# One fused four-layer block: the mean of squares of the norms made from two fp32r products inside a tile of the feed-forward

### Which function is being tuned?

```python
def _rmsnorm(x):
    return x * jax.lax.rsqrt(jnp.mean(x * x, axis=-1, keepdims=True) + EPS)

def _ada_rmsnorm(x, t, gamma_w, beta_w):
    gamma = (t @ gamma_w.T)[:, None, :]
    beta = (t @ beta_w.T)[:, None, :]
    return gamma * _rmsnorm(x) + beta
...
x = x + a_alpha * _attention(_ada_rmsnorm(x, t, attn_gamma_w, attn_beta_w), W_q, W_k, W_v, W_o)
return x + f_alpha * _swiglu(_ada_rmsnorm(x, t, ffn_gamma_w, ffn_beta_w), gate_w, hidden_w, out_w, out_b)
```

### What was edited?

In 11 of the 14 norm chains, those whose mean falls into half steps 5 to 17, the mean is no longer one float32 product. VectorE first rounds the sum of squares to fp32r (`sum_hi`) and then makes the remainder (`sum_lo`). It does both after the scaling of the feed-forward output and before the score maxima. TensorE makes two fp32r products with an fp32r copy of the mean matrix, and takes them between the gate and the value half of the first feed-forward tile instead of ahead of that tile. In half step 17 they stay ahead of the tile. The copy of the matrix is made once.

```diff
+                sum_hi, sum_lo = over(norm0.y15, "sum_hi", [P, T], F32R), over(norm0.y15, "sum_lo", [P, T], F32R, 2048)
+                mean_r = over(ones, "mean_r", [P, P], F32R)
+                n_piece = sem("n_piece")
...
+                pieced = [chain_of_unit[u] for u in range(FF_LAG + 1, UNITS + FF_LAG) if u in chain_of_unit]
...
+                        def sum_pieces(j):
+
+                            at = pieced.index(j) * 2 + 1
+                            dve.wait_ge(n_sum, j + 1)
+                            dve.wait_ge(n_ms, j)
+                            nc.vector.tensor_copy(sum_hi[:], n_y0[:]).then_inc(n_piece, 1)
+                            dve.wait_ge(n_piece, at + 1)
+                            nc.vector.tensor_tensor(sum_lo[:], n_y0[:], sum_hi[:].bitcast(F32), ALU.subtract).then_inc(n_piece, 1)
...
# VectorE, first fill step
+                            if u == 0:
+                                dve.wait_ge(r_psum, CHUNKS * 2)
+                                nc.vector.tensor_copy(mean_r[:], mean1[:]).then_inc(n_piece, 1)
...
# VectorE, joint half step
                             if ff_part(u - 1):
                                 leave_ff(*ff_part(u - 1))
+                            if j in pieced:
+                                sum_pieces(j)
                             if now and u > FF_LAG:
                                 maxima(u, 0)
                                 maxima(u, 1)
...
# TensorE
+                        def mean_of_pieces(j, u):
+
+                            pe.wait_ge(n_piece, pieced.index(j) * 2 + 3)
+                            pe.wait_ge(ysca_ready, min(u - 1, UNITS))
+                            nc.tensor.matmul(r0[:], mean_r[:], sum_hi[:], start=True, stop=False)
+                            nc.tensor.matmul(r0[:], mean_r[:], sum_lo[:], start=False, stop=True).then_inc(n_ms, 1)
+
-                        def gate_value(c, m):
+                        def gate_value(c, m, mean_of=None):
...
                                 mm.then_inc(done, 1)
+                                if off == 0 and mean_of:
+                                    mean_of_pieces(*mean_of)
...
-                            if j is not None and u > FF_LAG:
-                                mean(j, u)
+                            between = (j, u) if j in pieced and not last else None
+                            if j in pieced and last:
+                                mean_of_pieces(j, u)
                             if last:
                                 down_last(last[0])
                             if ff:
                                 c, m = ff[0], ff[1] * 4
-                                gate_value(c, m)
+                                gate_value(c, m, between)
```

### What does the profiler show before the change?

The page is one execution under the profiler, slowest core; times in us unless marked ns, Lnnn a source line. Parts: engine busy times, 40 slices in busy tenths (PEclk is TensorE's granted clock), DMA queues, the critical chain, the costliest instruction groups (busy, mean ns, idle before and its releaser), DMA issues. The chain is left out here.

```text
span 907.1 us, 22156 instructions
## 1 busy us (share of the span) xinstructions
PE 832.4 (92%) x9106; PEld 628.5 (69%) x9131; DVE 685.3 (76%) x864; ACT 499.6 (55%) x705; POOL 433.2 (48%) x293
## 2 busy tenths in 40 slices
PE   4789999999999977776899999999999998999996
PEld 3656666666676635665787788878878886777774
DVE  6586786867868896698788888887888866566466
ACT  4544444344535424665876677766867466365451
POOL 6361321313312362477578767777677646441100
PEclk9999999999999998888999999999999999999999
DMA  9414333242433334200000000000000000686781
GB/s 294 132 58 141 94 117 118 94 140 94 118 119 120 114 111 166 88 14 14 2 15 14 13 2 14 14 14 13 2 14 16 13 14 1 156 180 156 183 187 70
DMA packets 59788, 73.47 MB, mean 81 GB/s; under 512 B 20720, under 2 KB 45296, under 8 KB 59120
## 3 DMA queue, kind: packets, MB, share of 16 engines
q1 hardware_dynamic: 59696, 72.15, 29.0%
HBM read 46.57 MB, written 21.36 MB: 75 GB/s over the span
## 5 line engine op out<-in xcount | busy, mean ns | idle before, releaser
L902 ACT ACTIVATE g<-bank 128x512 f32<-128x512 f32 x64 | 38.4, 599 | 139.3 <-PE bank L406 139.2
L404 PE MATMUL bank<-norm_hi,ff_hi 128*128 128x512 f32 x256 | 108.7, 424 | 5.2 <-ACT f_g L1028 3.3
L405 PE MATMUL bank<-norm_lo,ff_hi 128*128 128x512 f32 x256 | 100.3, 392 | 0.0
L406 PE MATMUL bank<-norm_hi,ff_lo 128*128 128x512 f32 x256 | 100.0, 391 | 0.0
L1256 DVE TENSOR_TENSOR h<-bank,g 128x512 f32<-128x512 f32 x64 | 44.2, 691 | 70.4 <-PE bank L406 70.4
L787 POOL TENSOR_TENSOR pT_lo<-pr,pT_hi 128x1024 bf16<-128x1024 f32 x32 | 79.7, 2496 | 28.5 <-ACT pT_hi L1011 28.5
L406 PE MATMUL bank<-norm_hi,k_lo 128*128 128x512 f32 (+1 forms) x256 | 87.4, 341 | 0.0
L1503 DVE TENSOR_TENSOR f_lo<-f_h,f_hi 128x512 fp32r<-128x512 f32 x64 | 71.3, 1114 | 13.7 <-ACT f_hi L1035 13.7
L404 PE MATMUL bank<-norm_hi,k_hi 128*128 128x512 f32 x128 | 62.1, 485 | 4.8 <-DVE up_lo L416 2.4
L1498 DVE TENSOR_TENSOR f_h<-bank,f_g 128x512 f32<-128x512 f32 x64 | 43.8, 684 | 29.8 <-PE bank L406 25.0
L1754 PE MATMUL score<-raw_a,hsd 128*128 128x512 f32 x112 | 60.3, 621 | 5.2 <-ACT raw_b L913 5.2
(11 more groups left out here) (247 smaller groups left out, 2527.1 us busy)
## 6 DMA issues: line engine op xcount, KB each, us to landing
raw_a<-in_genW SPq DMA_DIRECT2D x64, 256.0 KB
generated<-raw_b SPq DMA_DIRECT2D x32, 512.0 KB, 3.1
wd<-generated SPq DMA_DIRECT2D x16, 512.0 KB, 5.8
wu<-generated SPq DMA_DIRECT2D x16, 512.0 KB, 7.1
x<-in_xT SPq DMA_DIRECT2D x8, 512.0 KB, 13.5
vB<-vT SPq DMA_DIRECT2D x64, 64.0 KB, 2.2
out_T<-o SPq DMA_DIRECT2D x16, 256.0 KB, 6.8
raw_a<-in_upT SPq DMA_DIRECT2D x4, 512.0 KB, 7.8
```

The lines of the kernel that those rows point to most:

```text
L404: nc.tensor.matmul(out_, w_hi, hi, start=start, stop=False)
L405: nc.tensor.matmul(out_, w_hi, lo, start=False, stop=False)
L406: return nc.tensor.matmul(out_, w_lo, hi, start=False, stop=stop)
L902: nc.scalar.activation(g[:, m % 2], bank[2 * (m % 2)][:], ACT.Gelu).then_inc(g_ready, 1)
```

### How fast was the old version?

| what | before |
|---|---|
| median of 3 runs | 909.06 us (908.1 to 911.05) |
| the profiled execution | 908.63 us, span 907.1 us |
| granted TensorE clock, mean | 0.983 |
| PE (TensorE) busy | 832.4 us, 92% |
| DVE (VectorE) busy | 685.3 us, 76% |
| ACT (ScalarE) busy | 499.6 us, 55% |
| POOL (GpSimd) busy | 433.2 us, 48% |

### Did it help?

The kernel now needs 4.2% more time.

The changed kernel took 947.23 us (944.36 to 950.81, 4 runs) against 910.05 us of the kernel before in the same comparison: a ratio of 1.0415, 95% interval 1.0387 to 1.0444. That is 37 us slower, and outside the range of 914 to 938 us. The profiled execution, the longest of the four, took 950.81 us, with a span of 949.3 us and a mean granted clock of 0.964 (0.983 before); the other three had 0.968 or 0.969.

A forecast was written before the change was run, and what follows sets the result against it. TensorE was taken to set the pace in the joint half steps. Ten half steps at 2.4 us give 24 us, half step 17 perhaps 1 us less apiece; with some absorbed, 22 us slower: 931 us, range 914 to 938 us.

The forecast's parts named there:

- half step 17: The half step without scores: claimed to lose perhaps 1 us less than the 2.4 us of each other half step.
- the main mechanism: In joint half steps, VectorE's rounding and remainder wait for GpSimd's running instructions, so TensorE waits about 3.2 us at the mean.
- the cost of that wait: At the mean, a half step pays 3.2 + 0.46 instead of 1.25 us, 2.4 us more; ten give 24 us.
- a deduction for idle time of VectorE: Over the whole kernel, VectorE's idle time absorbs some of the loss, so 22 us are taken in all.
- The mean before: In TensorE's stream, the float32 mean with its wait costs 1.25 us; two fp32r products 0.46 us, about 0.8 us less.
- The pieces would end: On VectorE, rounding ends near 548.0 and the remainder near 549.9, with the scores' end at 545.28; TensorE waits about 3.2 us.
- The maxima would come over 4 us later: On VectorE behind the pieces: score maxima over 4 us later, most of it still covered by value tile and weighted sums.

### Why was the prediction wrong?

The prediction said 931 us, range 914 to 938 us, slower. The kernel took 947.23 us. The direction was right, and so was the main mechanism, TensorE's wait for two VectorE instructions that GpSimd holds up; the loss was 37 us where 22 us were forecast. The step that failed first is the cost of that wait: the sum had no term for TensorE's clock behind it. The second is half step 17, and the third a deduction for idle time of VectorE.

The main cause, as forecast: the new rounding and subtraction on VectorE meet GpSimd instructions on SBUF, which hold them up, and TensorE, the engine that sets the pace here, stands still until they are done. In the changed kernel they took 2.35 and 1.63 us, and TensorE stood for 2.75 us per half step. With GpSimd made to wait until they were done they took 0.43 and 0.69 us, TensorE did not wait at the mean in half steps 5 to 13, and the kernel took 920.26 us instead of 947.23 us. With the pieces still made as late, but TensorE not waiting for them, it took 922.18 us. With the new place of the mean alone and no pieces it took 911.74 us, no different from 910.28 us before. So the place is not the cause. The 10 us left with GpSimd waiting are in part in half steps 5 to 13, whose maxima still end later (4.4 us), and in half step 17 (3.4 us).

That VectorE would have to wait was read from the profile of before, where the splits of the score maxima, 32 columns wide, took 1.2 us each and ended when GpSimd's additions ended. The Trainium skill, page "SBUF — State Buffer", section "SBUF: two separate sides", says that VectorE and GpSimd share one pair of ports as an exclusive lock: whichever starts first keeps it for the whole instruction, against VectorE instructions in a two-port mode or, where the GpSimd instruction reads SBUF, with two SBUF inputs. The trace agrees: the rounding was issued 0.07 us after the start of a GpSimd instruction of 2.14 us and ended 0.28 us behind its end.

Point by point:

- The mean before costs 1.25 us of TensorE's stream, two fp32r products 0.46 us, and a half step would pay 2.4 us more. This was not what missed: the half steps that kept their clock took 31.17 us against 28.72 us.
- The pieces would end 4.6 us after the end of the scores and TensorE would wait 3.2 us. They ended 4.3 us after it (565.42 against 561.14), and TensorE waited 2.75 us by the profile. By the starts, 3.71 us pass from the last gate product (562.33) to the first value product (566.04), so the mean with its wait costs 3.71 - 0.23 = 3.48 us where 3.66 us were forecast. That the half step still grew by the forecast 2.4 us is in part luck: some 0.2 us more arose elsewhere in it.
- The maxima would come over 4 us later and be mostly covered by the value tile and the weighted sums. They were covered in the changed kernel, but came only 2.1 us later (they ended 7.0 instead of 4.9 us after the end of the scores), because their two splits, which now met an idle GpSimd, took 0.18 and 0.19 us instead of 1.2 us each. Once the wait at the mean is taken away, they are the next limit: 1.27 us per half step with the pieces as late as before, 0.51 us with them early.
- What failed first: the sum had no term for the clock. It counted TensorE's standing still and took for granted that it would go on at full speed. In seven of the half steps 5 to 13 the granted clock fell to 1.2 GHz behind the wait, and products followed each other every 0.42 instead of 0.23 us. That cost 288.43 - 9 x 31.17 = 7.9 us in the profiled execution. With TensorE kept busy by idle products during the same wait, the clock stayed at 2.4 GHz and the nine half steps took 6.2 us less. The Trainium skill, page "TensorE: Matmul & The Clock Gate", section "What's actually happening", says that the clock passes at one of two rates, by how busy the array has been of late; the trace agrees, with 0.50 granted from 567.00 to 568.00 us of the changed kernel's trace, behind such a wait, and 1.00 throughout a half step that kept its clock.
- What failed second: half step 17, which has no score maxima, was put at 1.4 us, but from there to the end the kernel grew by 4.7 us. TensorE stood for 3.45 us at the mean, since the two products stay ahead of the tile there and no gate half covers the wait, and the products after it ran partly at half clock, 3.28 us instead of 1.97 us. With GpSimd waiting for the pieces TensorE still stood for 1.90 us.
- What failed third: the terms came to 25.4 us, and 3.4 us were taken off because VectorE's idle time would absorb them. Nothing was absorbed: the nine half steps and half step 15, which grew by 2.6 us, came to 24.7 us without the clock, where 24 us were forecast.

Together 22.1 + 7.9 + 2.6 + 4.7 = 37.3 us. The spans of the two profiled executions differ by 42.2 us, 5.0 us of which lie ahead of these half steps, so 37.2 us are left for them. That the medians differ by 37.2 us too is in part luck, as runs of the changed kernel lay between 944.36 and 950.81 us. The miss of 15 us is then 7.9 us of clock, 3.3 us of half step 17, 3.4 us of absorption and 0.7 us of the ten other half steps. What stays open: why two joint half steps kept their clock under the same wait, and how much of the whole time the half clock is (4 to 8 us by the medians and ratios of the runs).

### What carries over to other kernels?

Before a small instruction is given to VectorE ahead of something that the pacing engine waits for, look at what GpSimd does at that moment: where both work on SBUF, its time can be the rest of GpSimd's running instruction plus most of its own (here 2.07 + 0.28 us instead of 0.43 us), and a second one behind it is held up again (1.63 instead of 0.69 us). A product made cheaper on the pacing engine is worth its difference only if its inputs are there; here 0.8 us was saved and 2.75 us of waiting bought. Where the pacing engine is TensorE, price a new wait at more than its length, because the products behind it may run at half clock.

### What did the runs show of the hardware that was not expected?

Behind an idle time of 2.7 to 2.8 us in a half step in which TensorE otherwise hardly idles, its granted clock fell from 2.4 to 1.2 GHz for a while in seven of nine cases. With eleven bf16 products of 512 columns (2.55 us) in that idle time the clock stayed at full in all nine. The slow pace came with the first product behind the wait in two half steps, with the second in two, and only with the seventh in three. Half step 15, with 1.76 us of idle time, kept its clock. Yet in half step 17 of the kernel in which GpSimd waits, the clock was down behind idle times of 1.90 and 0.87 us with two products between them.

A VectorE instruction on 128x32 took 0.18 us with GpSimd idle and 1.2 us with GpSimd adding: here the wait for GpSimd was nearly all of its time. Not every VectorE instruction was held up: the two reductions of the score maxima, which read PSUM, took 2.36 us together before, with GpSimd at work beside them nearly throughout, and 2.34 us in the changed kernel, with GpSimd idle for the second half.
